# Packing routed rows in halves of 64, two experts to a pair, with the up projection in tiles of the PE array

**Profile.** One profiled execution on the slowest core, in us unless ns is written; L12 is line 12 of the kernel. 1 busy time (PEld: TensorE's weight loads), 2 busy tenths in 40 slices (PEclk: granted clock), 3 DMA queues, 4 the chain that ended last, 5 costly groups with the idle time before them and its releaser, 6 DMA issues.

```text
span 372.7 us, 9462 instructions
## 1 busy us (share of the span) xinstructions
PE 352.5 (95%) x3275; PEld 324.1 (87%) x3275; DVE 171.8 (46%) x517; ACT 160.5 (43%) x507; POOL 175.0 (47%) x234
## 2 busy tenths in 40 slices
PE   4899999999999999998889999999999999999992
PEld 3788788989999899988879899999999999999991
DVE  3466778888888864554423664112111111111111
ACT  1022232333333356666653633355555555555530
POOL 1567797977776765343111057500333333333333
PEclk9999999999999999999999999999999999999998
DMA  8835475899655311101000047654765766666310
GB/s 262 255 118 145 138 213 181 253 210 293 191 171 173 126 48 49 41 11 35 0 2 2 1 117 249 191 101 146 183 167 148 189 165 161 164 169 171 78 17 0
DMA packets 39591, 49.70 MB, mean 133 GB/s; under 512 B 9788, under 2 KB 31305, under 8 KB 39545
## 3 DMA queue, kind: packets, MB, share of 16 engines
q1 hardware_dynamic: 34521, 43.39, 38.9%
q0 software_dynamic: 5024, 5.72, 9.0%
HBM read 39.84 MB, written 10.27 MB: 134 GB/s over the span
## 4 chain that ended last, share of the span: by engine, by line
PE 87%; ACT 3%; DVE 3%; DMA 2%; SPq 2%; issue 1%; POOL 1%; POOLq 0%; DVEq 0%
PE up_banks L589 11%; PE conv_bank L476 9%; PE score_banks L606 7%; PE up_banks L597 7%; PE qk_bank L606 7%; PE conv_bank L606 7%; PE score_banks L539 7%; PE score_banks L589 4%; PE vo_bank L555 4%; PE score_banks L597 3%; PE turn_bank L481 2%; PE qk_bank L517 2%; PE qk_bank L518 2%; PE turn_bank L499 2%; PE conv_bank L567 1%; PE vo_bank L524 1%
## 5 line engine op out<-in xcount | busy, mean ns | idle before, releaser
L1234 POOL DMA_INDIRECT out<-ARENA,SLOT_ROWS x25 | 38.6, 1545 | 90.2 <-DVE ARENA L1133 69.0
L476 PE MATMUL conv_bank<-ARENA 128*128 128x192 f32 x216 | 42.7, 352 | 7.3 <-DMA ARENA<-in_conv_w 5.5
L778 ACT ACTIVATE HT<-up_banks,B1T 128x128 f32<-128x128 f32 x108 | 29.8, 375 | 37.9 <-PE up_banks L597 37.9
L476 PEld LDWEIGHTS conv_bank<-ARENA 128*128 128x128 f32 x216 | 38.3, 206 | 8.4 <-DMA ARENA<-in_conv_w 5.5
L1186 POOL TENSOR_TENSOR ARENA<-ARENA,R 108x768 f32<-108x768 f32 x16 | 23.9, 1495 | 38.5 <-DVE R L908 38.4
L589 PE MATMUL up_banks<-XN2T,W 128*128 128x128 f32 x216 | 27.3, 276 | 3.0 <-DVE QK L954 3.0
L589 PEld LDWEIGHTS up_banks<-XN2T,W 128*128 128x128 f32 x216 | 26.1, 192 | 3.9 <-DVE QK L954 3.9
L606 PE MATMUL score_banks<-W,HT 128*128 128x192 f32 x156 | 28.6, 333 | 0.3 <-issue 0.3
L1174 POOL TENSOR_TENSOR ARENA<-QK,GM 128x432 f32<-128x432 f32 x32 | 28.8, 922 | 0.0
L1224 POOL DMA_INDIRECT packed_tokens<-XN,SLOT x18 | 17.9, 992 | 21.9 <-DVE SLOT L1037 16.8
L539 PEld LDWEIGHTS score_banks<-QK,ARENA 48*108 48x108 f32 x512 | 25.7, 172 | 2.1 <-issue 2.1
(11 more groups left out here) (168 smaller groups left out, 791.0 us busy)
## 6 DMA issues: line engine op xcount, KB each, us to landing
ARENA<-in_w SPq DMA_DIRECT2D x25, 384.0 KB
ARENA<-in_patches SPq DMA_DIRECT2D x18, 384.0 KB, 3.7
ARENA<-v_rows SPq DMA_DIRECT2D x48, 108.0 KB
W<-in_w SPq DMA_DIRECT2D x9, 576.0 KB, 5.8
ARENA<-in_w_rest SPq DMA_DIRECT2D x50, 96.0 KB
packed_tokens<-ZERO POOLq DMA_DIRECT2D x1, 2425.0 KB, 16.5
ARENA<-packed_tokens SPq DMA_DIRECT2D x25, 97.0 KB, 2.9
v_rows<-ARENA SPq DMA_DIRECT2D x18, 96.0 KB, 1.7
```

The lines of the kernel that those rows point to most:

```text
L476: last = pe.matmul(conv_bank[:, 0:D], PT[t % 2][:, c * P:c * P + P], CW[:, c * D:c * D + D], start=c == 0, stop=c == KC - 1)
L778: last = act.activation(h[:, to:to + P], half(banks, g)[:, c * P:c * P + P], ACT.Gelu, bias=b1[:, bias:bias + 1])
L1234: pool.indirect_dma_start(out, bass.IndirectOffsetOnAxis(ap=SLOT_ROWS[:, 2 * n + 1:2 * n + 2].bitcast(I32), axis=0), YR[n % RING], None, b ...
```

**Starting point.**

| quantity | value |
|---|---|
| median of 3 runs | 374.35 us |
| the profiled execution | 374.54 us, span 372.7 us |
| TensorE busy (matmul) | 352.5 us, 95% of the span |
| TensorE busy (weight load) | 324.1 us, 87% |
| VectorE, ScalarE, GpSimd busy | 171.8, 160.5, 175.0 us |
| mean granted clock of TensorE | 0.996 |
| chain that ended last | TensorE 87%, ScalarE 3%, VectorE 3%, DMA 2% |

**Computes.**

```python
def _L0_ffn_ref(x, Ws, bs, W1, b1, W2, b2):     # D_MODEL 192, D_FF 768, N_EXPERTS 9
    xt = x.reshape(-1, d)
    route_prob = jax.nn.softmax(xt @ Ws + bs, axis=-1)
    p = jnp.max(route_prob, axis=-1)
    routes = jnp.argmax(route_prob, axis=-1)
    h = jax.nn.gelu(jnp.einsum('td,edf->tef', xt, W1) + b1, approximate=False)
    out = jnp.einsum('tef,efd->ted', h, W2) + b2
    common = out[:, 0, :]
    sel = jnp.take_along_axis(out, routes[:, None, None], axis=1)[:, 0, :]
    scaling = (p / jax.lax.stop_gradient(p))[:, None]
    pe = p[:, None]
    final = jnp.where((routes == 0)[:, None], common * scaling, pe * sel + (1.0 - pe) * common)
    return final.reshape(B, S, d)
```

**Change tried.** A half is 64 packed rows of one expert, and there are 43 halves, packed two and two into 22 pairs of 128 rows; the two halves of a pair may have different experts, and the last pair has one half. The array of packed rows has 22 blocks of 128 for 25.

The up weights of all experts are loaded once, after the last step of attention, into memory that the attention used. For each half, the expert's up weights (1152 columns) are copied within SBUF to a fixed place, by VectorE for the first half and by ScalarE for the second. The up projection of a half moves 64 columns: the part over 128 features is cut into weights of 64 columns, which go to the two column halves of the PE array in turn, and the last 64 features stay in the row halves. VectorE adds the bias of each half ahead of gelu, which then is one instruction for the pair. The down projection writes the first half's rows to partitions 0 to 63 and the second half's to 64 to 127, with weights of 64 columns; the down weights of the second half are loaded by DMA. The bias of the down projection is added half by half.

```diff
@@ -33,7 +33,12 @@
 WCOLS = DFF + FH
 EXPERTS = 9
 EPS = 1e-5
-GROUPS = (TOKENS + (EXPERTS - 1) * (P - 1)) // P
+
+HALF = P // 2
+HALVES = (TOKENS + (EXPERTS - 1) * (HALF - 1)) // HALF
+PAIRS = (HALVES + 1) // 2
+GROUPS = 2 * PAIRS
+EXPERT_HALVES = TOKENS // HALF
...
 
-        ARENA_COLS = 12608
+
+        ARENA_COLS = 12608 + WCOLS
         ARENA = sb("ARENA", ARENA_COLS)
-        marks = [0]
+        marks = [WCOLS]
...
         marks[0] = 0
-        W1R = [cut(WCOLS) for _ in range(RING)]
-        XTF = [cut(2 * P) for _ in range(RING)]
-        XF = [cut(ROW) for _ in range(RING)]
-        YR = [cut(D) for _ in range(RING)]
-        BASE = [cut(D) for _ in range(4)]
+        W1ALL = cut(EXPERTS * WCOLS)
+        W1 = W1ALL[:, 0:WCOLS]
+        HB = [cut(DFF) for _ in range(2)]
+        HT = [sb(f"HT{i}", DFF) for i in range(2)]
         HTR = HT + [cut(DFF) for _ in range(2)]
+
+        WUP = [XN2T[:, i * WCOLS:(i + 1) * WCOLS] for i in range(4)]
+
+        WDOWN = [XN2[:, i * W2_COLS:(i + 1) * W2_COLS] for i in range(2)]
+
+        marks[0] = 0
+
+        def cut_k(n):
+            a = 2 * TOKENS + marks[0]
+            marks[0] += n
+            assert marks[0] <= 2 * TOKENS, marks
+            return QK[:, a:a + n]
+
+        XTF = [cut_k(2 * P) for _ in range(RING)]
+        XF = [cut_k(ROW) for _ in range(RING)]
+        YR = [cut_k(D) for _ in range(RING)]
+        BASE = [cut_k(D) for _ in range(4)]
...
-            def load_up(dst, e, landed):
-                sp.dma_start(dst[:, 0:DFF], w1[:, bass.ds(e * DFF, DFF)]).then_inc(landed, 16)
+            def load_up(e0, e1, landed):
+
+                dst = W1ALL[:, e0 * WCOLS:e1 * WCOLS].rearrange("p (e n) -> p e n", n=WCOLS)
+                sp.dma_start(dst[:, :, 0:DFF], w1[:, e0 * DFF:e1 * DFF].rearrange("p (e n) -> p e n", n=DFF)).then_inc(landed, 16)
+                rest = w1_rest[0:DB, e0 * DFF:e1 * DFF].rearrange("p (e n) -> p e n", n=DFF)
                 for g in range(2):
-                    sp.dma_start(dst[g * DB:g * DB + DB, DFF:WCOLS],
-                                 w1_rest[0:DB, bass.ds(e * DFF + g * FH, FH)]).then_inc(landed, 16)
+                    sp.dma_start(dst[g * DB:g * DB + DB, :, DFF:WCOLS], rest[:, :, g * FH:(g + 1) * FH]).then_inc(landed, 16)
...
-            def load_group_up(n):
-                if n >= RING:
-                    sp.wait_ge(f1_done, 2 * (TILES + n - RING + 1))
-                expert = sp.value_load(GROUP_EXPERT[0:1, n:n + 1], min_val=0, max_val=EXPERTS - 1)
-                load_up(W1R[n % RING], expert, w1_in[n % RING])
-
-            sp.wait_ge(groups_ready, 1)
-            for n in range(2):
-                load_group_up(n)
+            def load_down_weights(n):
+
+                if 2 * n + 1 < HALVES:
+                    if n >= 2:
+                        sp.wait_ge(y_done, TILES + 2 * (n - 1))
+                    expert = sp.value_load(GROUP_EXPERT[0:1, 2 * n + 1:2 * n + 2], min_val=0, max_val=EXPERTS - 1)
+                    sp.dma_start(WDOWN[n % 2], w2[:, bass.ds(expert * W2_COLS, W2_COLS)]).then_inc(down_w_in[n % 2], 16)
+
+
+            sp.wait_ge(pv_done, FOURS)
+            sp.wait_ge(h_plus_xn, TILES)
+            for r in range(2):
+                sp.wait_ge(v_stored[r], 16 * (TILES // 2))
+            for e in range(1, EXPERTS):
+                load_up(e, e + 1, up_w_in)
             for t in range(BASES_FIRST):
                 store_base(t)
-            for n in range(2, RING):
-                load_group_up(n)
             sp.wait_ge(scattered, 16 * TILES)
             for n in range(2):
                 load_group(n)
             sp.dma_start(SLOT_ROWS[:, :].rearrange("p (g w) -> p g w", w=2),
                          packed.rearrange("(g p) w -> p g w", p=P)[:, :, D:ROW]).then_inc(slot_rows_in, 16)
+            sp.wait_ge(groups_ready, 1)
+            for n in range(2):
+                load_down_weights(n)
             for n in range(2, RING):
                 load_group(n)
             for t in range(BASES_FIRST, TILES):
                 store_base(t)
-            for n in range(RING, GROUPS):
-                load_group(n)
-                load_group_up(n)
+            for n in range(2, PAIRS):
+                if n + 2 < PAIRS:
+                    load_group(n + 2)
+                load_down_weights(n)
             for ring4 in range(4):
                 sp.wait_ge(out_stored[ring4], 16 * len(range(ring4, TILES, 4)))
             for r in range(RING):
-                sp.wait_ge(y_added[r], 16 * len(range(r, GROUPS, RING)))
+                sp.wait_ge(y_added[r], 16 * len(range(r, PAIRS, RING)))
...
                 return score_banks if n % 2 else up_banks
+
+            def halves_of(n):
+                return range(2 if 2 * n + 1 < HALVES else 1)
...
-            def group_up(ns):
-                for n in ns:
-                    pe.wait_ge(w1_in[n % RING], 48 * (n // RING + 1))
-                    pe.wait_ge(ffn_xt, n + 1)
-                    if n == 1:
-                        pe.wait_ge(y_used, TILES)
-                    up_wide(TILES + n, XTF[n % RING], W1R[n % RING], group_banks(n), TILES + n - 2 if n != 1 else None)
-                for n in ns:
-                    up_rest(XTF[n % RING], W1R[n % RING], group_banks(n))
+            def group_up(n):
+
+                pe.wait_ge(ffn_xt, n + 1)
+                if n == 0:
+                    pe.wait_ge(gelu_done, 2 * TILES)
+                elif n == 1:
+                    pe.wait_ge(y_used, TILES)
+                else:
+                    pe.wait_ge(half_biased, 2 * (n - 1))
+                banks, x = group_banks(n), XTF[n % RING]
+                for h in halves_of(n):
+                    pe.wait_ge(up_w_copied[h], n + 1)
+                    for c in range(FC):
+                        g, at = c // (FC // 2), c % (FC // 2) * P
+                        for b in range(2):
+                            pe.matmul(half(banks, g)[b * HALF:(b + 1) * HALF, at + h * HALF:at + (h + 1) * HALF],
+                                      WUP[n % 2 * 2 + h][:, c * P + b * HALF:c * P + (b + 1) * HALF], x[:, h * HALF:(h + 1) * HALF],
+                                      start=h == 0 and at == 0, stop=False, skip_group_check=True)
+                for h in halves_of(n):
+                    for c in range(FC // 2):
+                        at = c * P
+                        for g in range(2):
+                            rows = slice(g * DB, g * DB + DB)
+                            last = pe.matmul(half(banks, g)[:, at + h * HALF:at + (h + 1) * HALF],
+                                             WUP[n % 2 * 2 + h][rows, DFF + at:DFF + at + P], x[rows, P + h * HALF:P + (h + 1) * HALF],
+                                             start=False, stop=True, skip_group_check=True)
+                            if c == FC // 2 - 1:
+                                last.then_inc(half_up_done, 1)
 
             def group_down(n):
-                expert = pe.value_load(GROUP_EXPERT[0:1, n:n + 1], min_val=0, max_val=EXPERTS - 1)
+                expert = pe.value_load(GROUP_EXPERT[0:1, 2 * n:2 * n + 1], min_val=0, max_val=EXPERTS - 1)
                 if n >= 2:
-                    pe.wait_ge(y_used, TILES + n - 1)
-                down(TILES + n, HTR[n % RING], expert, qk_bank if n % 2 else conv_bank)
-
-            for n in range(GROUPS):
-                if n + 2 < GROUPS:
+                    pe.wait_ge(y_used, TILES + 2 * (n - 1))
+                pe.wait_ge(pair_gelu_done, n + 1)
+                if 2 * n + 1 < HALVES:
+                    pe.wait_ge(down_w_in[n % 2], 16 * (n // 2 + 1))
+                to = qk_bank if n % 2 else conv_bank
+                for c in range(FC):
+                    for h in halves_of(n):
+
+                        w = WDOWN[n % 2][:, c * D:(c + 1) * D] if h else W2[:, bass.ds((expert * FC + c) * D, D)]
+                        last = pe.matmul(to[h * HALF:(h + 1) * HALF, 0:D], HTR[n % RING][:, c * P + h * HALF:c * P + (h + 1) * HALF],
+                                         w, start=c == 0, stop=c == FC - 1)
+                        if c == FC - 1:
+                            last.then_inc(y_done, 1)
+
+            for n in range(PAIRS):
+                if n + 2 < PAIRS:
                     transpose_group(n + 2)
-                group_up((n,))
+                group_up(n)
                 if n >= 1:
                     group_down(n - 1)
-            group_down(GROUPS - 1)
+            group_down(PAIRS - 1)
...
+            def copy_up_weights(n):
+
+                if 2 * n + 1 < HALVES:
+                    expert = act.value_load(GROUP_EXPERT[0:1, 2 * n + 1:2 * n + 2], min_val=0, max_val=EXPERTS - 1)
+                    if n >= 2:
+                        act.wait_ge(half_up_done, 4 * (n - 1))
+                    act.activation(WUP[n % 2 * 2 + 1], W1ALL[:, bass.ds(expert * WCOLS, WCOLS)], ACT.Copy).then_inc(up_w_copied[1], 1)
+
+            act.wait_ge(groups_ready, 1)
```

(141 more changed lines are left out.)

**Effect.** New time over old: 1.0254, so slower.

The changed kernel took 388.57 us, the median of 4 runs (382.84 to 392.33); the kernel before, run beside it, 374.98 us (373.47 to 376.22). The ratio is 1.0254, with a 95% interval of 1.0153 to 1.0356: slower by 2.5%, some 9.5 us. Two of the four executions (391.07 and 392.33 us, granted clock 0.973 and 0.977) stand in the median but not in the ratio, which goes by the other two (382.84 and 386.07 us, 384.46 us in the middle).

What follows compares the result with a forecast made beforehand. TensorE was taken to bound the routed stage: 21 pairs at 5.4 us plus 3.7 us make 117.1 us for 114.3 (+2.8), and about 2 us come before the first pair, so 374.35 + 4.8, or 379 us, between 368 and 395.

Steps and rivals of the forecast that it cites:

- TensorE bounds the stage: Stage of routed groups: TensorE sets the pace; 25 groups cost 114.3 us, the pairs would take 117.1 us, so +2.8 us.
- The rates of small instructions: Up projection of a pair: 0.035 us x 48 = 1.7 us wide part, 0.055 to 0.07 us x 24 = 1.3 to 1.7 us rest.
- The down projection overlaps in the two column halves: Down projection of a pair: if its column halves overlap, it stays near 2.2 us with the transposes.
- The sum of a pair, 5.4 us: One pair on TensorE, up and down projections with transposes: 5.2 to 5.6 us, 5.4 us likely.
- VectorE comes close and may set the pace in places: VectorE's work per pair: about 3.5 us or more of additions, copy and scaling, plus 2 us for five expert-number reads.
- About 2 us more before the first pair: Start of the stage: about 2 us added, since VectorE copies the first pair's weights only after the last common tile.

**Why the prediction was right, and where it was short.**

The main cause: a pair of halves needs two experts' up weights, and the part of the up projection over the last 64 features pays for both. In the timelines it takes 1.48 us a pair where it took 0.87 us a group; with only this part issued in halves in the kernel before, nothing else changed, the kernel went from 374.24 to 390.75 us. Together with the gaps around column-half instructions it makes a pair 5.50 us where a group took 4.57 us. 21 x 0.93 = 19.5 us is more than the 3 x 4.57 = 13.7 us that three groups give back. The difference, 5.8 us, counts the last pair, which has one half only, as a whole group; in the trace, from the first up projection to the last down projection and without waits for rows, it is 5.1 us. The rest of the loss is a later start of the stage and waits for packed rows.

- **TensorE bounds the stage, and the gain of fewer groups is eaten by the small instructions of the up projection.** Right, and shown from both sides. With the up projection in halves in the kernel before, without copies or pairs, it took 394.42 us for 375.18. With the pairs and all their copies but the up projection in the old 12 and 12 instructions, the second half with the first's weights, it took 373.94 us for the changed kernel's 384.46 (the middle of 382.84 and 386.07 us; the median of all four executions is 388.57).
- **The rates of small instructions, read from the attention steps (0.035 us each in column halves, 0.051 us and more in row halves).** Right in kind, and close: the forecast was 1.7 us for the 48 wide ones and 1.3 to 1.7 us for the 24 others, and the trace has 1.55 and 1.48 us. The Trainium skill says in "TensorE: Matmul & The Clock Gate", section "LDWEIGHTS (loading the stationary operand)", that a load's time goes by its columns and not by the rows contracted. The traces agree: 12 loads of 128 rows by 128 columns and 24 of 64 rows by 128 columns, which go to the two row halves side by side, both took 1.42 us.
- **The down projection overlaps in the two column halves.** Right: 24 instructions with 192 columns took 2.10 us with the gap behind them, where 12 on the full array took 1.89 us. The forecast had 2.2 us for this and the transposes, as before; it was 2.47 us. This is the term of a pair that was too small. The difference is in gaps at changes between the full array and column halves: the weight loads began 0.20 us late ahead of the up projection and 0.28 us late behind the down projection. The forecast put them at nothing. With the wide part alone in column halves in the kernel before, a group grew by 0.21 us though the part itself took 1.55 us for 1.54. The Trainium skill, "TensorEngine Tiling (Array Packing)", section "Key Properties", says that a change of tiling mode drains the engine; by that rule the gap belongs to the change. The place of the gaps agrees for column halves: at 362.47 and 367.45 us in the trace of the changed kernel a down projection in column halves is followed by an up projection in column halves with no transposes between them, and the weight loads go on without a gap. Ahead of the row halves and behind them no gap of this kind shows.
- **The sum of a pair, 5.4 us.** It was 5.50 us, 0.1 us more, which is 2.1 us over 21 pairs. That it came so close is in part luck: the 0.15 us too much for the wide part stood against the 0.27 us too little for the down projection and the transposes. All pairs together were to cost 2.8 us more than the 25 groups, and cost 5.1.
- **VectorE comes close and may set the pace in places.** It did not. The forecast's sum was also wrong: by its own rate of 0.36 us for 192 columns VectorE's six instructions of a pair come to 4.7 us, not to 3.5, and with 2 us of reads of expert numbers that would be longer than the pair. The rate did not hold: the copy of 1152 columns took 0.76 us and the bias additions 0.56 us each, and all six instructions together 2.9 us. VectorE waited for TensorE ahead of the first bias addition of 21 of the 22 pairs, by 1.7 us on average. The reads of an expert number showed as 0.2 us more often than the forecast's 0.43. The Trainium skill, "VectorE: DVE Perf Modes", section "The perf-mode tier table", says that a float32 copy within SBUF can run at twice the rate of an operation on two tensors; the copy, three times as wide as a bias addition and 1.4 times as long (2.2 times the columns in the same time), agrees.
- **About 2 us more before the first pair, since VectorE copies its weights late.** The late copies were right, but the size was short by half, 3.9 us more than before, and a wait was missing: VectorE stood 2.89 us in a wait for stored output rows ahead of the copies. With the first two copies moved ahead of that wait (and the rows loaded a pair earlier in both kernels) the time fell from 385.32 to 381.18 us. In the traces 2.6 us of this is the start itself and 1.2 us the first up projection, which had run at the lower clock. The start is then still 1.2 us longer than before the change; TensorE waits there for ScalarE, which copies the second half's weights.
- **Not in the forecast: waits for packed rows.** The load of a pair's rows stood in the queue behind a wait for an earlier down projection and a load of 576 KB. In the trace it added 2.2 us over 18 pairs. With the rows a pair earlier the pairs ran at 5.50 us throughout, but the time, 385.32 us, was no lower than the changed kernel's 384.46, so that the gain is shown by the traces and not by the timing.
- **Not in the forecast: the granted clock.** The changed kernel's four executions had mean clocks of 0.973 to 0.995 and spans of 381.0 to 390.5 us, the two lowest clocks with the two longest spans. In the trace with the rows loaded a pair earlier, the idle 2.83 us ahead of the first pair was followed by a stretch at 1.2 GHz that cost about 1.2 us. "TensorE: Matmul & The Clock Gate" of the Trainium skill says, in section "What's actually happening", that an idle engine falls to 1.2 GHz. This trace agrees; in two others, of the changed kernel itself and of the one with one set of weights, the same gap of 2.94 and 2.95 us was followed by no such stretch. A lower clock is not the changed kernel's alone: the kernel before had 0.980 to 0.997 in 20 executions, the changed kernel with one set of weights 0.976 to 0.988 in ten, and in three traces the clock fell to 0.50 for some microseconds between 184 and 195 us, in the steps of attention and expert 0 that no edit touches. Where it fell in the slowest executions was not seen, since no trace of them was taken, and it stays open.

In sum, the forecast of 379 us was 5.5 us under the changed kernel's 384.46 us and near 10 us under the median of all four executions, 388.57 us; both lie inside the forecast range of 368 to 395 us. With both waits mended the kernel took 381.18 us beside 375.18: of the 6.0 us left, longer pairs make about 5.1 us by the traces, for which the forecast had 2.8 us, and the start of the stage 1.2 us. The rest of the miss is what the start cost beyond the forecast, the waits for rows and the clock.

**What to carry to other kernels.**

Before packing two experts into one block, count weights and moved columns for each part: a part whose weight loads already set the time pays in full for a second set of weights, however few columns it moves. Here 12% fewer blocks (22 for 25) were worth 13.7 us, and 0.93 us more in each of 21 blocks cost 19.5 us. Take the rate of small instructions from the same kernel's own small ones, and add the gap at each change between the full array and its column halves. A block that needs its weights copied first also needs that copy ahead of every wait that the copying engine may stand in.

**What the runs showed of the hardware.**

- In column halves, 48 matmuls of 64 weight columns and 64 moved columns took 1.55 us, the same as 12 of 128 and 128 (1.54 us). Four times the instructions at a quarter of the work each cost nothing but the gap ahead of them.
- The first column-half weights after full-array transposes began 0.20 us late each time, and full-array weights after a column-half down projection 0.28 us late. Column-half weights after a column-half down projection had no such gap.
- After 2.83 us in which TensorE was idle it ran at 1.2 GHz in one execution; after 2.94 us in another the same instructions took their usual 1.62 us.
- After an idle stretch of 1.45 us and about as much work, the clock stood at 0.50 from 191 to 194 us in one execution, and 12 weight loads took 2.66 us; in another, after an idle stretch of 1.44 us at the same place, they took their usual 1.42 us.
